# A graph-attention kernel whose 13th gather step of some blocks moves from GpSimd to SyncE and ScalarE

**Profile.** One profiled execution on the slowest core, in us unless ns is written; L12 is line 12 of the kernel. 1 busy time (PEld: TensorE's weight loads), 2 busy tenths in 40 slices (PEclk: granted clock), 3 DMA queues, 4 the chain that ended last, 5 costly groups with the idle time before them and its releaser, 6 DMA issues.

```text
span 4475.6 us, 21418 instructions
## 1 busy us (share of the span) xinstructions
PE 819.7 (18%) x3685; PEld 777.7 (17%) x3685; DVE 2485.9 (56%) x3242; ACT 1369.4 (31%) x1012; POOL 3341.0 (75%) x3530
## 2 busy tenths in 40 slices
PE   6301112121211112121211112121211111121200
PEld 4301112121211112121211112121211111121200
DVE  7526555555555555555555555555555555555553
ACT  8103333333333333333333333333333333332320
POOL 6777777777777777777777777777777777777756
PEclk6755555555555555555555555555555555555555
DMA  8334444444444444444444444444444444444453
GB/s 277 124 112 133 132 140 136 144 135 144 136 139 140 133 139 135 143 136 143 135 143 136 135 140 132 144 136 143 136 143 136 135 140 131 143 136 144 135 173 97
DMA packets 189543, 627.99 MB, mean 140 GB/s; under 512 B 74865, under 2 KB 75634, under 8 KB 188882
## 3 DMA queue, kind: packets, MB, share of 16 engines
q0 software_dynamic: 115936, 252.37, 23.3%
q1 hardware_dynamic: 73586, 375.40, 23.0%
HBM read 382.66 MB, written 244.86 MB: 140 GB/s over the span
## 4 chain that ended last, share of the span: by engine, by line
POOL 72%; issue 24%; DVE 2%; DMA 1%; POOLq 0%; ACT 0%; DVEq 0%; SPq 0%; ACTq 0%
POOL slots L293 70%; POOL tdst_scratch L296 2%; DMA V<-in_dst_dram,chunk_i 1%; DVE pen L450 1%; POOL V L293 1%; POOLq L174 0%; DVE V L596 0%; ACT pen L359 0%; DMA state_scratch<-R 0%; POOLq L327 0%; DVE V L606 0%; DVEq L621 0%; DVE pen_a L508 0%; DMA cols<-in_cols_dram 0%; ACT R L414 0%
## 5 line engine op out<-in xcount | busy, mean ns | idle before, releaser
L293 POOL DMA_INDIRECT slots<-rows_scratch,idx x3224 | 3051.3, 946 | 982.5 <-issue 982.5
L757 PE MATMUL ae<-w_att,eab 128*128 128x8 f32 x3224 | 706.6, 361 | 3349.1 <-DVE z L575 3347.4
L757 PEld LDWEIGHTS ae<-w_att,eab 128*128 128x128 f32 x3224 | 695.9, 331 | 3360.0 <-DVE z L575 2417.0
L606 DVE TENSOR_TENSOR_SCAN V<-A,V 128x1848 f32<-128x1848 f32 x248 | 993.5, 4006 | 18.1
L403 ACT ACTIVATE A<-D 128x1848 f32<-128x1848 f32 x248 | 425.1, 1714 | 1848.2 <-DVE V L606 1848.2
L570 DVE TENSOR_TENSOR z<-slots,big 128x52 f32<-128x52 f32 x248 | 62.1, 250 | 1547.9 <-DMA slots<-rows_scratch,idx 1547.9
L414 ACT COPY R<-V 128x1768 f32<-128x1768 f32 x248 | 791.1, 3190 | 2.8 <-DVE V L606 2.8
L596 DVE TENSOR_TENSOR V<-slots,wexp 128x1716 f32<-128x1716 f32 x124 | 401.8, 3240 | 13.8
L596 DVE TENSOR_TENSOR V<-slots,extra 128x1716 f32<-128x1716 f32 x124 | 400.5, 3230 | 13.8
L401 ACT ACTIVATE wexp<-D 128x52 f32<-128x52 f32 x124 | 27.0, 218 | 547.8 <-DVEq L591 547.8
L401 ACT ACTIVATE extra<-D 128x52 f32<-128x52 f32 x124 | 27.0, 218 | 462.7 <-DVEq L591 462.7
(11 more groups left out here) (155 smaller groups left out, 532.3 us busy)
## 6 DMA issues: line engine op xcount, KB each, us to landing
state_scratch<-R SPq DMA_DIRECT2D x248, 884.0 KB, 3.9
eab<-in_ea_dram SPq DMA_DIRECT2D x126, 832.0 KB, 6.4
slots<-rows_scratch,idx POOLq DMA_INDIRECT x3224, 2.6
rows_scratch<-slots SPq DMA_DIRECT2D x14, 476.0 KB, 2.6
tdst_scratch<-eab SPq DMA_DIRECT2D x4, 1612.0 KB, 7.3
big<-tdst_scratch SPq DMA_DIRECT2D x8, 806.0 KB, 10.9
big<-in_x_t_dram SPq DMA_DIRECT2D x14, 448.0 KB, 8.5
big<-in_x_dram SPq DMA_DIRECT2D x7, 896.0 KB, 11.8
```

The source lines that it names most:

```text
L293: pool.indirect_dma_start(buf, None, table, bass.IndirectOffsetOnAxis(ap=index, axis=0)).then_inc(done, 16)
L606: nc.vector.tensor_tensor_scan(V[:, k, 0:VAL * COL], a_all, V[:, k, 0:VAL * COL], 0.0, ALU.mult, ALU.add).then_inc(scanned, 1)
L757: last = mm(ps_ae[k][:, n * 2 * H:(n + 1) * 2 * H], eab[:, k, n * P:(n + 1) * P], w_att[:, :], start=True, stop=True)
```

**Starting point.**

| what | value |
|---|---|
| median of 3 runs | 4483.82 us |
| the profiled execution's own time | 4477.97 us |
| its span | 4475.6 us |
| GpSimd busy | 3341.0 us, 75% |
| VectorE busy | 2485.9 us, 56% |
| ScalarE busy | 1369.4 us, 31% |
| TensorE matmul busy, granted clock | 819.7 us, 18%, 0.51 |
| chain that ended last | GpSimd 72%, issue 24%, VectorE 2% |
| SyncE's waits for ScalarE's copy to R (line 414) | 3744.2 us in 248 waits |
| issue to landing of a 6 KB load (`a_sb`) | 2.1 us |
| one block, from one logit addition to the next | 16.25 us (2214.24 to 2230.49) |

**Task.**

```python
h = (node_features @ W_node.T).reshape(num_nodes, H, HD)        # H = 4, HD = 32
e = (edge_features @ W_edge.T).reshape(num_edges, H, HD)
att = sum(concat([h[src], h[tgt], e]) * a, axis=-1)             # one logit per edge and head
att = where(att > 0, att, 0.2 * att)
m = maximum(segment_max(att, tgt), 0.0)
ex = exp(att - m[tgt])
denom = segment_sum(ex, tgt) + (num_edges - deg) * exp(-m)
out = x + segment_sum(ex / denom[tgt] * h[src], tgt)
```

**Change tried.** Two things are changed. First, the edge attributes are laid out anew, so that in each pair of blocks four matmuls stream 416 columns of them past a stationary matrix of weights, and VectorE transposes the sum (`ae_t`) once in a pair. Second, in blocks 2, 5 and 8 of each eight, with few exceptions at the ends of the loop, GpSimd gathers 12 steps, and the 128 rows of the 13th are fetched one at a time: SyncE and ScalarE load byte offsets, which the chip computed from the node numbers, into registers, and issue one 544-byte DMA per row. `SINGLE_JOBS` lists for each block of the eight (7, 0, 1, ...) which rows are fetched in its body: the number of the single, the first partition, SyncE's rows and ScalarE's rows. VectorE waits for all of them before the block's logits. The last iteration is taken out of the loop.

```diff
+SINGLES = (2, 5, 8)
+SINGLE_JOBS = {7: [(0, 0, 16, 12), (2, 104, 14, 10)], 0: [(0, 28, 30, 22)], 1: [(0, 80, 27, 21)], 2: [(1, 0, 25, 19)], 3: [(1, 44, 25, 19)], 4: [(1, 88, 23, 17)], 5: [(2, 0, 30, 22)], 6: [(2, 52, 30, 22)]}
...
+        def single_rows(eng, m, p0, n, done):
+            slot = SINGLES[m] % SLOTS
+            for a in range(p0, p0 + n, 16):
+                b = min(a + 16, p0 + n)
+                _, at = nc.values_load_multi_w_load_instructions(
+                    sidx[0:1, m, a:b], engines=(eng.engine,), min_val=0, max_val=(NP - 1) * 4 * ROW,
+                    skip_runtime_bounds_check_because="row offsets of node numbers of the input")
+                for j in range(b - a):
+                    eng.dma_start(slots[a + j:a + j + 1, slot * KB + KB - 1, :].bitcast(mybir.dt.uint8), row_bytes[ds(at[j], 4 * ROW)]).then_inc(done, 16)
...
 # SyncE, body(it, q)
                 if not (isinstance(i, int) and i == 0):
                     store(i - 1, 1 - q % 2)
+                for m, p0, n, _ in SINGLE_JOBS.get(q, ()):
+                    if not late(it, m, q):
+                        lap = single_lap(it, m, q)
+                        sp.wait_ge(sidx_dma[m], lap * 16 + 16)
+                        after(sp, val_done, lap * UN + SINGLES[m] - SLOTS + 1)
+                        sp.sem_inc(single_turn, 1)
+                        single_rows(sp, m, p0, n, row_dma[q, m, "sp"])
...
 # GpSimd, body(it, q)
-                for j in range(KB):
+                i = it * UN + q
+                for j in range(pool_steps(i if isinstance(i, int) else UN + q)):
                     gather(slots[:, s * KB + j, :], rows[:, :], idx[:, q // SLOTS, s * KB + j:s * KB + j + 1], gather_dma[s])
...
 # ScalarE, body(it, q)
                 if not (isinstance(i, int) and i == 0):
                     copy_state(i - 1, 1 - v, it, q)
+                for m, p0, n_sp, n in SINGLE_JOBS.get(q, ()):
+                    if not late(it, m, q):
+                        lap = single_lap(it, m, q)
+                        act.wait_ge(sidx_dma[m], lap * 16 + 16)
+                        after(act, val_done, lap * UN + SINGLES[m] - SLOTS + 1)
+                        act.sem_inc(single_turn, 1)
+                        single_rows(act, m, p0 + n_sp, n, row_dma[q, m, "act"])
...
 # VectorE, logits(it, q)
-                dve.wait_ge(gather_dma[s], it * (32 * KB) + 16 * KB * (q // SLOTS + 1))
+                if v == 0:
+                    dve.wait_ge(ae_done, it * (UN // 2) + q // 2 + 1)
+                    nc.vector.transpose(ae_t[:, :], ps_ae[q // 2 % 2][:, 0:KB * Q]).then_inc(ae_taken, 1)
+                dve.wait_ge(gather_dma[s], gathered(it, q))
+                if by_single(i if isinstance(i, int) else UN + q):
+                    for k, jobs in SINGLE_JOBS.items():
+                        for m, _, n_sp, n_act in jobs:
+                            if SINGLES[m] % UN == q:
+                                lap = it if SINGLES[m] < UN else it - 1
+                                dve.wait_ge(row_dma[k, m, "sp"], lap * (16 * n_sp) + 16 * n_sp)
+                                dve.wait_ge(row_dma[k, m, "act"], lap * (16 * n_act) + 16 * n_act)
...
 # TensorE, body(it, q)
-                    for n in range(KB):
-                        last = mm(ps_ae[k][:, n * 2 * H:(n + 1) * 2 * H], eab[:, k, n * P:(n + 1) * P], w_att[:, :], start=True, stop=True)
+                    for a in range(4):
+                        last = mm(ps_ae[k][:, 0:KB * Q], w_att[:, a * P:(a + 1) * P], eab[:, k, a * KB * Q:(a + 1) * KB * Q],
+                                  start=a == 0, stop=a == 3)
                     last.then_inc(ae_done, 1)
```

More of the change, by code:

```diff
@@ L32, with graph_attention_kernel @@
 RING = 8
+SINGLES = (2, 5, 8)
+SINGLE_JOBS = {7: [(0, 0, 16, 12), (2, 104, 14, 10)], 0: [(0, 28, 30, 22)], 1: [(0, 80, 27, 21)], 2: [(1, 0, 25, 19)], 3: [(1, 44, 25, 19)], 4: [(1, 88, 23, 17)], 5: [(2, 0, 30, 22)], 6: [(2, 52, 30, 22)]}
 PIECES = 8
 PT = T // PIECES
-def graph_attention_kernel(nc, x, x_t, src, dstf, dst16, lasts, ends, first, ea, w_node, w_node_t, a_blk, we2,
+Q = 32
+GW = P + Q
+def graph_attention_kernel(nc, x, x_t, src, dstf, dst16, lasts, ends, first, single, ea, w_node, w_node_t, a_blk, we2,
                            ident_c, centre_c, cols_c, out):
@@ L47, in graph_attention_kernel @@
     tdst_d = nc.dram_tensor("tdst_scratch", [P * T + NP, H], fp32).ap()
+    at_d = nc.dram_tensor("at_scratch", [1, (ITERS + 1) * len(SINGLES) * P], i32).ap()
     state_d = nc.dram_tensor("state_scratch", [P * T + 1, ROW], fp32).ap()
@@ L65, in graph_attention_kernel @@
         idx = sb("idx", [P, 2, SLOTS * KB], i32)
+        s_node = sb("s_node", [P, (ITERS + 1) * len(SINGLES)], i32)
+        s_byte = sb("s_byte", [P, (ITERS + 1) * len(SINGLES)], i32)
+        sidx = sb("sidx", [1, len(SINGLES), P], i32)
         slots = sb("slots", [P, SLOTS * KB, ROW], fp32)
@@ L77, in graph_attention_kernel @@
         D2 = sb("D2", [P, 2, H * COL], fp32)
-        w_att = sb("w_att", [P, 2 * H], fp32)
+        w_att = sb("w_att", [P, 4 * GW], fp32)
+        ae_t = sb("ae_t", [P, KB * Q], fp32)
         w_ext = sb("w_ext", [P, D + 2 * H], fp32)
@@ L157, in graph_attention_kernel @@
         gather_dma = [sem(f"gather_dma{k}") for k in range(SLOTS)]
+        sidx_dma = [sem(f"sidx_dma{k}") for k in range(len(SINGLES))]
+        row_dma = {(k, m, e): sem(f"row_dma_{e}{k}_{m}") for k, jobs in SINGLE_JOBS.items() for m, _, _, _ in jobs
+                   for e in ("sp", "act")}
+        sidx_taken, single_turn = sem("sidx_taken"), sem("single_turn")
+        nodes_loaded, bytes_ready, bytes_stored = sem("nodes_loaded"), sem("bytes_ready"), sem("bytes_stored")
         store_dma = [sem(f"store_dma{k}") for k in range(2)]
-        ae_done, logits_done, d_ready, w_ready, a_ready, val_done, scanned, copied = (
-            sem("ae_done"), sem("logits_done"), sem("d_ready"), sem("w_ready"), sem("a_ready"), sem("val_done"),
+        ae_done, ae_taken, d_ready, w_ready, a_ready, val_done, scanned, copied = (
+            sem("ae_done"), sem("ae_taken"), sem("d_ready"), sem("w_ready"), sem("a_ready"), sem("val_done"),
             sem("scanned"), sem("copied"))
@@ L174, in after, with by_single, pool_steps, gathered @@
                 eng.wait_ge(s, v)
+        def by_single(i):
+            return (i % UN in SINGLES or (i and i + UN in [a + i - i % UN for a in SINGLES])) and i > 0
+        def pool_steps(i):
+            return KB - 1 if by_single(i) else KB
+        def gathered(it, q):
+            s = q % SLOTS
+            lap = sum(pool_steps(UN + b) for b in range(UN) if b % SLOTS == s)
+            done = sum(pool_steps(b) for b in range(q + 1) if b % SLOTS == s)
+            if isinstance(it, int) and it == 0:
+                return 16 * done
+            one = sum(pool_steps(UN + b) for b in range(q + 1) if b % SLOTS == s)
+            zero = sum(pool_steps(b) for b in range(UN) if b % SLOTS == s)
+            return it * (16 * lap) + 16 * (zero + one - lap)
+        row_bytes = rows.rearrange("n r -> (n r)").bitcast(mybir.dt.uint8)
+        def single_rows(eng, m, p0, n, done):
[7 more added lines that the diff above has]
+                    eng.dma_start(slots[a + j:a + j + 1, slot * KB + KB - 1, :].bitcast(mybir.dt.uint8), row_bytes[ds(at[j], 4 * ROW)]).then_inc(done, 16)
+        def late(it, m, q):
+            return isinstance(it, int) and (it + (1 if SINGLES[m] <= q else 0)) * UN + SINGLES[m] >= EB
+        def single_lap(it, m, q):
+            return it + (1 if SINGLES[m] <= q else 0)
         def loop(eng, body):
@@ L178, in loop @@
                 body(0, q)
-            with eng.Fori(1, ITERS) as it:
+            with eng.Fori(1, ITERS - 1) as it:
                 for q in range(UN):
                     body(it, q)
+            for q in range(UN):
+                body(ITERS - 1, q)
         EB = ITERS * UN
@@ L237, in _ @@
             sp.dma_start(idx[:, 0, :], src[:, 0:SLOTS * KB]).then_inc(idx_dma[0], 16)
+            sp.dma_start(s_node[:, :], single.rearrange("a (p k) -> (a p) k", p=P)).then_inc(nodes_loaded, 16)
             sp.wait_ge(filled, 1)
@@ L248, in _ @@
                         sp.dma_start(eab[:, d, :], ea[d * P:(d + 1) * P, :]).then_inc(ea_dma[d], 16)
+            sp.wait_ge(bytes_ready, 1)
+            sp.dma_start(at_d.rearrange("a (p k) -> (a p) k", p=P), s_byte[:, :]).then_inc(bytes_stored, 16)
             sp.dma_start(tnode_d.rearrange("(p w) h -> p (w h)", p=P), tnode[:, :, :].rearrange("p w h -> p (w h)")).then_inc(tnode_stored, 16)
@@ L255, in _ @@
                 sp.dma_start(big[:, a:b], td_rows[:, a:b]).then_inc(td_dma[k], 16)
+            sp.wait_ge(bytes_stored, 16)
+            for m in range(len(SINGLES)):
+                sp.dma_start(sidx[:, m, :], at_d[:, m * P:(m + 1) * P]).then_inc(sidx_dma[m], 16)
+            for k in range(2):
+                sp.wait_ge(rows_stored[k], 16 * (STEPS // 2))
```

(76 more changed lines are left out.)

**Estimate beforehand.** VectorE and ScalarE's loop bounds, over GpSimd: 5 x 13.9 + 3 x 17.5 + 80 x 0.41 = 154.8 us per eight blocks. Over 31 iterations 4799 us, plus 448 outside, 5247; predicted 5250 us, range 4750 to 5700.

**Outcome.** The kernel now needs 24.9% more time.

The changed kernel takes 5599.93 us (median of 8 runs, 5595.66 to 5606.14) where the kernel before took 4483.5 us: a ratio of 1.249, 95% interval 1.2478 to 1.2505. It is 1116 us slower.

A forecast was written before the change was run, and what follows sets the result against it.

The forecast's parts named there:

- GpSimd alone would need 126.4 us for eight blocks instead of 130.2: GpSimd's gathers in the block loop: removing three in eight blocks cuts its own need from 130.2 to 126.4 us.
- The matmuls and the transpose are off the path: The new matmuls and VectorE's transpose were claimed to lie off the path that sets the time; no size given.
- The loop needs 13.9 us where nothing new stands in it: VectorE and ScalarE's loop, scan end to scan end, claimed to take 13.9 us a block without a wait for rows.
- three terms, 4.86, 1.4 and 7.5 us: Parts of that loop: 4.86 exponential and copy, at least 1.4 maximum scan to value product, 7.5 product and scan.
- Four slots can't average three long periods in eight away: Blocks 2, 5 and 8 take 17.5 us plus rows; four slots can't average eight blocks' 154.8 us down to GpSimd's 126.4.
- A row costs 0.41 us with its register load: SyncE's issue of single rows: estimated 0.41 us each with register load, 80 rows in an iteration of eight blocks.
- instead of 0.6: The store behind the copy in bodies before blocks 2, 5 and 8: 0.6 us before the rows are issued.
- the landing: The last rows of blocks 2, 5 and 8: about 2.1 us to land after issue, before the logits.
- The other side, an issue under 0.05 us that hides the rows: One-row issue under 0.05 us: rows hide, GpSimd stays bound, 93 gathers fall away, about 4368 us; chance of faster 0.10.

**Why the prediction was right in direction and short in size.**

The main cause is a new wait, placed on the loop of VectorE and ScalarE. The last rows of blocks 2, 5 and 8 are issued in the body just before, behind that body's copy to R and its store, and the block's logits can't start until they land: 92 waits of 22.0 us, 2020.6 us in all. With the rows in a buffer of their own and issued at the same place the kernel took 5605.8 us; with nothing changed from there but issuing them two blocks earlier it took 4369.1 us. That difference of 1237 us covers the whole loss of 1116 us and the gain of some 112 us that the change was good for. The prediction had this mechanism; 5600 us lies in its range, 350 us above its forecast, and one term accounts for most of that.

- **GpSimd alone would need 126.4 us for eight blocks instead of 130.2.** Right: with the wait gone the kernel took 4369.1 us, where 31 x 126.4 + 448 gives 4366. (104 x 1.25 is 130.0 and not 130.2, which matters little.)
- **The matmuls and the transpose are off the path.** Right: that half alone took 4480.75 us against 4480.85.
- **The loop needs 13.9 us where nothing new stands in it.** Right: 13.8 us in four of the five short periods that the trace was read for, 14.6 in the other. The prediction's own three terms, 4.86, 1.4 and 7.5 us, add up to 13.76 and not 13.9.
- **Four slots can't average three long periods in eight away.** Right, and it depends on the number. With one such block in eight the wait was still 19.0 us, but seven short periods repay it (with the changed kernel's periods 7 x 13.8 + 30.2 = 126.8 us, under GpSimd's 103 x 1.25 = 128.8), GpSimd waited 13.7 us for slots in the whole run, and the kernel took 4451.3 us, 0.7% less than before. Three long periods come to 5 x 13.8 + 30.2 + 34.0 + 31.8 = 165 us, and nothing repays them.
- **A row costs 0.41 us with its register load, so eight blocks take 154.8 us and the kernel 5250 us.** This term was mis-sized, an estimate that no row of the kernel before gave; eight blocks took 165.7 us. In the three bodies that count, SyncE took 12.06, 14.69 and 13.60 us for 23, 30 and 27 rows, 0.50 us each, which is 7.6 us more than 80 x 0.41. With rows 0.33 us apart, 0.41 left 0.08 us for the register load. The loads took 3.11 + 1.21, 2.78 + 1.35 and 2.82 + 1.42 us, 12.7 us in all or 0.16 us a row, during which no row left. The Trainium skill states about 200 ns for one register ("Runtime: NRT & Kernel Launch", section "Instruction fetch mechanics"), on a page that speaks of loads from HBM. This trace, with loads from on-chip memory, agrees with it in part only: 3.11 us for 16 offsets is 0.19 us each, but 1.35 us for 14 is 0.10 and ScalarE's 0.95 us for 12 is 0.08. The rest of the missing 10.9 us is in front of the rows. The store was done 1.2 to 2.0 us after the copy instead of 0.6, because index, attribute or offset loads or the rows of the body before stood ahead of it. In two of the three periods ScalarE, still issuing rows, began its exponential some 1 us after the scan had ended. Together these come to 4.7 us, and the landing gave some 1.3 us back: the logits began 2.3, 1.5 and 1.2 us after SyncE's last issue instead of 2.1.
- **The other side, an issue under 0.05 us that hides the rows.** It did not happen; the 4368 us worked out for it is nevertheless the time that the kernel reached once the rows were hidden, by issuing them earlier.

**What to carry to other kernels.**

When work is moved from the busiest engine to idle queues, ask when its result is due as well as whether the queues have room: here both queues had the time (the same issues fit into a 4369 us kernel), and only the moment of issue was wrong. If the destination comes free too late for an early start, a small buffer of its own can buy the lead. A long period now and then costs next to nothing while the short ones between can repay it through the buffers, so compare the sum over the whole cycle with the bound before counting one wait as a loss.

**What the runs showed of the hardware that had not been expected.**

Loading the offsets into registers holds up a queue for about half as long as issuing the rows that they point to: on SyncE 12.7 us for 80 offsets in three bodies, 0.16 us each, beside 0.33 us from row to row. The price isn't one per offset: SyncE took 1.35 us for 14 and 2.8 to 3.1 us for 16, ScalarE 0.95 us for 12 and 3.61 us for 16. In the table of jobs SyncE's batches all start at a multiple of four offsets and ScalarE's don't, but for the one of 12; whether that matters no run tested. A DMA of one 544-byte row isn't free because it is small: its issue takes 228 ns on SyncE and 214 ns on ScalarE, against 0.35 to 0.38 us for the store of the whole state. The traffic of the rows, on the other hand, is next to nothing: ScalarE's 5030 rows took 0.3% of the DMA engines' time.
